# Image embedding written out in straight code, with a centred projection and its bias as a weight row

**Trace summary.** How to read it: one execution, slowest core, us unless ns; L and a number is a source line. 1 busy time by engine, 2 the same in 40 slices (tenths; PEclk the granted TensorE clock), 3 DMA queues, 4 the chain that set the end, 5 groups by cost and what they waited for, 6 DMA issues and landing times. The chain is left out here.

```text
span 1265.8 us, 35316 instructions
## 1 busy us (share of the span) xinstructions
PE 1058.9 (84%) x12843; PEld 1001.9 (79%) x12843; DVE 756.9 (60%) x2335; ACT 673.2 (53%) x1531; POOL 385.5 (30%) x388
## 2 busy tenths in 40 slices
PE   1398988157559999999997599993899999999998
PEld 0388988034449889898995599993899999999998
DVE  3276986866482655647456377775455555555554
ACT  3255664047382424243343266653677777777775
POOL 6777400330001211203122035555133223233232
PEclk9688999578599999999998699996899999999999
DMA  8865521231401334244344789972111111111110
GB/s 201 192 92 132 133 63 49 75 159 48 160 1 32 87 80 129 69 131 106 94 114 121 229 273 295 310 237 84 46 48 49 53 47 48 50 52 50 51 51 18
DMA packets 161294, 134.74 MB, mean 106 GB/s; under 512 B 77556, under 2 KB 150250, under 8 KB 160078
## 3 DMA queue, kind: packets, MB, share of 16 engines
q1 hardware_dynamic: 147166, 112.32, 33.0%
q0 software_dynamic: 10384, 17.49, 4.4%
q10 hardware_dynamic: 3600, 3.01, 0.9%
HBM read 90.07 MB, written 43.53 MB: 106 GB/s over the span
## 5 line engine op out<-in xcount | busy, mean ns | idle before, releaser
L2329 PE MATMUL ph<-zt,wc 64*128 64x128 f32 x3204 | 197.9, 273 | 1.8 <-ACT ht L2230 1.3
L2321 PE MATMUL py<-w2c,ht 64*128 64x192 f32 x2136 | 195.8, 327 | 1.0 <-DVE yb L2271 1.0
L2329 PEld LDWEIGHTS ph<-zt,wc 64*128 64x128 f32 x3204 | 194.8, 189 | 2.1 <-ACT zt L2224 2.1
L2209 POOL DMA_INDIRECT out_dram<-ob,xr x89 | 109.6, 1232 | 271.5 <-DVE ob L2275 267.5
L2230 ACT ACTIVATE ht<-ph,wc 128x128 f32<-128x128 f32 x534 | 158.0, 381 | 50.8 <-PE ph L2329 50.8
L2321 PEld LDWEIGHTS py<-w2c,ht 64*128 64x128 f32 x2136 | 174.8, 188 | 1.3 <-issue 1.3
L348 PE MATMUL ps_y<-wg,xt 128*112 128x192 f32 x672 | 126.6, 341 | 28.7 <-DVE yg L438 28.7
L348 PEld LDWEIGHTS ps_y<-wg,xt 128*112 128x112 f32 x672 | 113.3, 186 | 30.7 <-DVE yg L438 26.4
L1445 POOL TENSOR_TENSOR bd<-rr,mc 128x656 f32<-128x656 f32 x48 | 61.6, 1283 | 235.6 <-PE pb L1602 135.5
L2240 ACT COPY w2c<-w2e 128x1152 f32 x89 | 102.6, 1153 | 44.0 <-PE py L2321 43.7
L2269 DVE TENSOR_TENSOR yb<-py,b2e 128x192 f32<-128x192 f32 x89 | 31.9, 358 | 155.4 <-PE py L2321 155.4
(11 more groups left out here) (331 smaller groups left out, 1899.3 us busy)
## 6 DMA issues: line engine op xcount, KB each, us to landing
y<-yd SPq DMA_DIRECT2D x41, 384.0 KB, 4.9
gp<-kd SPq DMA_DIRECT2D x48, 246.0 KB, 2.8
xr<-xs SPq DMA_DIRECT2D x89, 98.0 KB, 1.9
yd<-yt SPq DMA_DIRECT2D x24, 336.0 KB, 3.1
hb<-h SPq DMA_DIRECT2D x41, 192.0 KB, 5.5
yd<-yt SPq DMA_DIRECT2D x20, 384.0 KB, 3.4
xg<-in_x SPq DMA_DIRECT2D x48, 112.0 KB
xg<-in_x SPq DMA_DIRECT2D x16, 294.0 KB
```

The source lines that it names most:

```text
L2209: pool.indirect_dma_start(out, bass.IndirectOffsetOnAxis(ap=xr[i % XB][:, ROW - 1:ROW].bitcast(I32), axis=0), ob[i % NB][:], None, bounds_ ...
L2321: m = pe.matmul(py[h][:], ht[i % NB][r, k, :], w2c[i % 2][r, k, :], start=(k == 0), stop=(k == FC - 1))
L2329: return pe.matmul(ph[c % 4][:, c // 4, :], wc[i % NB][r, f:f + 128], zt[i % NB][r, part, :], start=start, stop=stop, skip_group_check=True)
```

**Timings so far.**

| what | value |
|---|---|
| median of 3 runs | 1267.46 us (1266.25 to 1268.61) |
| profiled execution, its time | 1267.55 us |
| its span in the trace | 1265.8 us |
| TensorE busy | 1058.9 us (84%) |
| VectorE busy | 756.9 us (60%) |
| ScalarE busy | 673.2 us (53%) |
| GpSimd busy | 385.5 us (30%) |
| mean granted TensorE clock | 0.927 of full speed |
| first instruction of the text stage | 238.58 us |

**Reference program.**

```python
# x: (32, 3, 224, 224); patches of 16 x 16 x 3 = 768 values, 14 x 14 of them, dim 192
def _layernorm(x, gamma, beta):
    mu = jnp.mean(x, axis=-1, keepdims=True)
    var = jnp.mean(jnp.square(x - mu), axis=-1, keepdims=True)
    return (x - mu) * jax.lax.rsqrt(var + EPS) * gamma + beta
...
t = _layernorm(patches, ln1_g, ln1_b)          # over the 768 values of a patch
t = t @ W_proj + b_proj                        # 768 -> 192
t = _layernorm(t, ln2_g, ln2_b)
t = concat([cls_token, t]) + pos_embedding     # the image rows
# then text embedding, a state-space mixer with a convolution, and an expert layer on all 325 rows of 32 samples
```

**Modification.** The hardware loops become straight code. The first group is loaded as pieces of one image and one colour, in 8 and then 6 grid columns, from two queues, and each part has its own statistics and square root. The weight is centred over its 192 outputs, so that the projection has mean zero; the bias takes the place of the first row of the weight (the first value of each patch tile is set to 1, and the first row is taken from the others, since a normalised patch sums to zero). The second layernorm's statistics and its gain are taken straight from PSUM, and the pass that subtracted the mean is gone. Two columns share a PSUM bank and are taken together; one copy takes out a turned column instead of two. Group 1 is loaded ahead of the text tables and the positions; the variable table is made later in VectorE's stream, and statistics and scaling are spread over the pairs by a table. The mixer's table functions are split in two, with the second group of piece loads issued between them.

```diff
+        def piece(eng, g, b, c, lo, hi, arrived):
+            eng.dma_start(xg[g % 2][b:R:GB, c * PATCH:(c + 1) * PATCH, lo * PATCH:hi * PATCH],
+                          xv[g * GB + b][:, c, :, lo * PATCH:hi * PATCH]).then_inc(arrived, 16)
+
+        def first_rows():
+            return [(b, c) for b in BORDER for c in range(CH)]
 
...
-            def whole(g):
-                for b in BORDER:
-                    sp.dma_start(xg[g][b:R:GB, :, :].rearrange("r (c p) w -> r c (p w)", c=CH),
-                                 xv[g * GB + b].rearrange("h c p w -> h c (p w)")).then_inc(x_in[g % 2][0], 16)
...
+            for b, c in first_rows()[:BY_SP]:
+                piece(sp, 0, b, c, 0, FIRST, x_in[0])
+            for b, c in first_rows()[:BY_SP]:
+                piece(sp, 0, b, c, FIRST, GRID, x_rest[0])
+            for b in BORDER:
+                sp.dma_start(xg[1][b:R:GB, :, :].rearrange("r (c p) w -> r c (p w)", c=CH),
+                             xv[GB + b].rearrange("h c p w -> h c (p w)")).then_inc(x_in[1], 16)
...
-            whole(1)
             sp.wait_ge(tab, TAB_MADE)
             sp.dma_start(dr["var_tab"].rearrange("(p j) f -> p (j f)", p=128), vt[:].rearrange("p j f -> p (j f)")
                           ).then_inc(tab, 16)
             tables.store(sp)
             for g in range(2, NGRP):
-                for n, (lo, hi) in enumerate(PIECES):
+                for lo, hi, landed in ((0, FIRST, x_in), (FIRST, GRID, x_rest)):
                     sp.wait_ge(x_normed, GRID * (g - 2) + hi)
-                    for b in BORDER:
-                        for c in range(CH):
-                            sp.dma_start(xg[g % 2][b:R:GB, c * PATCH:(c + 1) * PATCH,
-                                                   lo * PATCH:hi * PATCH],
-                                         xv[g * GB + b][:, c, :, lo * PATCH:hi * PATCH]).then_inc(x_in[g % 2][n], 16)
+                    for b, c in first_rows():
+                        piece(sp, g, b, c, lo, hi, landed[g % 2])
...
         @block.scalar
         def _(act):
-            for n, name in enumerate(("x_txt", "itok_BS_0_4095")):
-                act.dma_start(idr[:, n, :], io[name]).then_inc(ids, 16)
+            tables.load(act)
             act.dma_start(wp[:, :, :, :].rearrange("p n c d -> p n (c d)"), wv).then_inc(w_in, 16)
             with nc.allow_non_contiguous_dma(reason="per-feature vectors of a few values"):
                 act.dma_start(g1[:], gv).then_inc(w_in, 16)
                 act.dma_start(b1[:], bv).then_inc(w_in, 16)
-            for tile, name in ((bias1, "L0_tok_b_proj"), (g2, "L0_tok_ln2_g"), (b2, "L0_tok_ln2_b")):
-                act.dma_start(tile[:], io[name].partition_broadcast(R)).then_inc(w_in, 16)
+            act.dma_start(bias1[:], io["L0_tok_b_proj"].unsqueeze(0)).then_inc(w_in, 16)
+            for b, c in first_rows()[BY_SP:]:
+                piece(act, 0, b, c, 0, FIRST, x_in[0])
+            tables.decays(act)
+            for b, c in first_rows()[BY_SP:]:
+                piece(act, 0, b, c, FIRST, GRID, x_rest[0])
+            for n, name in enumerate(("x_txt", "itok_BS_0_4095")):
+                act.dma_start(idr[:, n, :], io[name]).then_inc(ids, 16)
+            for tile, name in ((g2, "L0_tok_ln2_g"), (b2, "L0_tok_ln2_b")):
+                act.dma_start(tile[:], io[name].partition_broadcast(R)).then_inc(pos_in, 16)
             act.wait_ge(misc, 1)
             act.dma_start(h0.rearrange("(b t) d -> b t d", t=LP)[:, L:LP, :].rearrange("b t d -> b (t d)"),
                           zrow[:]).then_inc(misc, 16)
-
...
+            tables.exponentials(act)
...
+            def normalise(i):
+                g, w = divmod(i, GRID)
+                part = [n for n, (pg, lo, hi) in enumerate(PARTS1) if pg == g and lo <= w < hi][0]
+                act.wait_ge(x_rstd, part + 1)
+                x = xg[g % 2][:, :, w * PATCH:(w + 1) * PATCH]
+                shift, scale = nb[g % 2][:, w:w + 1], rs[g % 2][:, w:w + 1]
+                act.activation(xc[i % 2][:, 0, 1:PATCH], x[:, 0, 1:PATCH], ACT.Identity, bias=shift, scale=scale)
+                act.activation(xc[i % 2][:, 1:, :], x[:, 1:, :], ACT.Identity, bias=shift, scale=scale
                                ).then_inc(x_normed, 1)
 
-            def take(i, j):
+            def take(i):
                 act.wait_ge(turned, i + 1)
-                act.wait_ge(projected, i + 1)
-                act.copy(xt[j][:, 0:3, :], ps_t[j][0][:])
-                act.copy(xt[j][:, 3:6, :], ps_t[j][1][:]).then_inc(turned_out, 1)
-
-            act.sem_inc(projected, 2)
+                if i >= 2:
+                    act.wait_ge(projected, i - 1)
+                act.copy(xt[i % 2][:, :, :].rearrange("p (a k) r -> p a (k r)", a=2), ps_t[i % 2]).then_inc(turned_out, 1)
+
             def root_y(n, lo=0, hi=GRID):
...
-            def project(i, j):
-                pe.wait_ge(turned_out, i + 3)
-                pe.wait_ge(y_taken, i + 1)
+            def project(i):
+                n = i // 2
+                pe.wait_ge(turned_out, i + 1)
+                if n >= 2 and i % 2 == 0:
+                    pe.wait_ge(y_taken, i - 2)
                 for k in range(KC):
-                    m = pe.matmul(ps_y[j][:], xt[j][:, k, :], wg[:, k, :], start=(k == 0), stop=(k == KC - 1))
+                    m = pe.matmul(ps_y[n % 2][:, i % 2, :], xt[i % 2][:, k, :], wg[:, k, :], start=(k == 0),
+                                  stop=(k == KC - 1))
                 m.then_inc(projected, 1)
...
+            def y_take(n):
+                dve.wait_ge(projected, 2 * n + 2)
+                for j in range(2):
+                    g, w = divmod(2 * n + j, GRID)
+                    dve.tensor_tensor(yg[g % NY][:, w, 0:D], ps_y[n % 2][:, j, :], g2[:], ALU.mult)
+                    dve.bn_stats(sty[:, w, :], ps_y[n % 2][:, j, :]).then_inc(y_taken, 1)
...
-            def y_take(g, w, j):
-                i = g * GRID + w
-                dve.wait_ge(projected, i + 3)
-                dve.tensor_tensor(y_col(g, w), ps_y[j][:], bias1[:], ALU.add).then_inc(y_taken, 1)
...
-            def scale_mul(g, w, n):
-                for a in range(n):
-                    r = y_col(g, w + a)
-                    dve.scalar_tensor_tensor(out=r, in0=r, scalar=muy[:, bass.ds(w + a, 1)], in1=g2[:],
-                                             op0=ALU.subtract, op1=ALU.mult).then_inc(y_mid, 1)
-
-            def scale_add(g, w, n):
-                for a in range(n):
-                    dve.wait_ge(y_mid, g * GRID + w + a + 1)
...
+            def scale_rows(g, lo, hi):
+                for w in range(lo, hi):
+                    r = yg[g % NY][:, w, 0:D]
+                    dve.scalar_tensor_tensor(out=r, in0=r, scalar=rsy[:, w:w + 1], in1=pos[:, w, :],
                                              op0=ALU.mult, op1=ALU.add).then_inc(y_scaled, 1)
...
+                for w in range(lo, hi):
+                    dve.wait_ge(y_scaled, g * GRID + w + 1)
+                    dve.bn_stats(yg[g % NY][:, w, D:HR], yg[g % NY][:, w, 0:D]).then_inc(row_done, 1)
+
+            def weights():
+                dve.wait_ge(w_in, 16 * W_LOADS)
+                for k in range(KC):
+                    c, n = k // 2, k % 2
+                    t = dve.tensor_scalar(wg[:, k, :], wp[:, n, c, :], g1[:, n, c:c + 1], None, ALU.mult)
+                link(t)
+                link(dve.tensor_reduce(wm[:, :], wg[:, :, :], AX.X, ALU.add))
+                link(dve.tensor_scalar(wm[:, :], wm[:, :], 1.0 / D, None, ALU.mult))
+                dve.tensor_tensor(wg[:, :, :], wg[:, :, :], wm[:, :].unsqueeze(2).to_broadcast([128, KC, D]), ALU.subtract
+                                  ).then_inc(w_ready, 1)
+                dve.wait_ge(bias_mm, 1)
+                link(dve.tensor_tensor(bias1[:], bias1[:], ps_b[:], ALU.add))
+                link(dve.tensor_reduce(bm[:], bias1[:], AX.X, ALU.add))
+                link(dve.tensor_scalar(bm[:], bm[:], 1.0 / D, None, ALU.mult))
+                link(dve.tensor_scalar(bias1[:], bias1[:], bm[:, 0:1], None, ALU.subtract))
+                dve.wait_ge(w_sum, 1)
+                link(dve.tensor_tensor(wg[:, :, :], wg[:, :, :], ps_w.unsqueeze(1).to_broadcast([128, KC, D]),
+                                       ALU.subtract))
+                dve.tensor_copy(wg[0:1, 0, :], bias1[:]).then_inc(w_ready, 1)
...
+            def variable_table():
+                dve.wait_ge(tab, COLS_IN)
+                dve.tensor_copy(vt[:, :, NF:NF + 4], vcol[:].rearrange("p n j -> p j n")).then_inc(tab, 1)
+                dve.tensor_copy(vt[:, :, NF + 4:NF + 6].bitcast(I32), vint[:].rearrange("p n j -> p j n")).then_inc(tab, 1)
...
+            HALF = GRID // 2
+            weights()
+            dve.wait_ge(x_in[0], 16 * GB * CH)
+            x_stats(0, 0, FIRST)
+            x_moments(0)
+            x_scales(0)
             dve.wait_ge(ids, IDS_IN)
```

(255 more changed lines are left out.)

90 lines of the change are left out of this document (19 added, 71 removed).

**Effect.** Run time went up by 1.6%.

The changed kernel took 1288.95 us (median of 4 runs, 1287.54 to 1291.32), the kernel before 1268.03 us beside it: a ratio of 1.0165, 95% interval 1.0138 to 1.0191, so 20.9 us slower. The profiled execution's span is 1285.9 us against 1265.8.

A forecast was written before the change was run, and what follows sets the result against it. Image stage bound first by loads (SyncE's pieces, 0.86 us each), then by TensorE at 2.53 us a column; group 2 landing near 130 instead of 119.36 makes it 11 us later, plus 1 for restart: 1279 us, range 1256 to 1292.

The forecast's parts named there:

- The first projection is taken no sooner: Image stage start: first take waits for position rows behind group 1, about 62 us; four projections done instead of two, 5 us gained.
- The table is made at about 74 us, the pieces start near 87, group 2 is complete near 130: SyncE's loads: late variable table holds SyncE; pieces start near 87 instead of 75.72, group 2 complete near 130 instead of 119.36.
- After that landing the stage takes as long as before: Image stage, from group 2's landing to the last image store: about the same as before, 118.4 us.
- The restart: TensorE in the image stage: 1 us added to the 11 us by which the stage was to be later.
- What is lighter on VectorE: After group 2's landing: four statistics columns a pair, 1.01 us each, exceed TensorE's 5.06 us sometimes; shorter tail roughly offsets that.
- The way to the other side: Image stage: SyncE not held, group 2 landed by 119 us, no bubbles; ends some 13 us earlier, 1254 us; chance of faster 0.20.

**Why the prediction was right, and what it missed.**

The main cause of the loss is the place of the variable table. In the changed kernel VectorE makes it after the fourth pair of columns instead of ahead of the first, and SyncE, which works its list in order, stands 14.4 us in front of its store, which leaves at 76.55 us instead of 43.23. The mixer tables and then the 96 picture pieces of groups 2 and 3 are behind that store in the list, so the pieces begin at 91.30 us instead of 75.72 and group 2 is complete at 135.41 us instead of 119.36. Of the 33 us by which the store moved, only 15.6 reach the pieces, since before the change SyncE stood 16.4 us at the mixer tables instead, until 60.16. With the table made early again, and nothing else, the kernel took 1275.8 us instead of 1289.0; with the table late and nothing else, the old kernel took 1284.4 us instead of 1269.0.

Point by point:

- *The first projection is taken no sooner, because it waits for position rows that are issued behind group 1.* Predicted about 62 us, measured 63.96 against 64.70 before. The start that was rebuilt to be earlier is spent there: VectorE waits 10.92 us for the last of those loads.
- *The table is made at about 74 us, the pieces start near 87, group 2 is complete near 130.* Measured 76.55, 91.30 and 135.41. The step is right, and the links came 2.6, 4.3 and 5.4 us later than said. By the trace the pieces are bound by their issue: 96 in 83.74 us, 0.87 us each, while the DMA engines were busy for 0.57 of the time between 100 and 180 us. The Trainium skill ("DMA: Bandwidth & Descriptors", section "Issuing engines are not separate DMA queues") says that issuing from several engines only saves the time to initiate, usually small beside the transfer. The trace does not agree for these pieces: 48 of them took 42 us to issue, and the group was complete 2 us after the last. No run issued them from two engines.
- *After that landing the stage takes as long as before, 118.4 us to the last image store, plus 1 us for TensorE's restart.* Measured 122.4 us (from 135.41 to 257.83, the end of the last image store). The term was mis-sized by 4 us, and that it came so close is luck, for it hid large ones that nearly cancel. The restart adds nothing: behind that landing the first twelve matmul records took 4.15 us here and 4.18 before. By TensorE's timelines 24 columns had been projected at the landing, against 20 before, which is worth 10.1 us at 2.53 us a column, and the tail behind TensorE's last matmul is 3.2 us shorter. Against that, TensorE's first matmul comes 4.6 us later after the landing, and from there to its last matmul it loses 24.7 us to idle time and slow restarts instead of 12.0. Most of that loss is a new stall, and the prediction did not have its mechanism.
- *The new stall.* ScalarE's list has a square root for each part of the first layernorm ahead of that part's first column, and VectorE finishes the moments for it too late; ScalarE stands at the root, and TensorE gets no normalised column. With SyncE sending the pictures ahead of the tables, all in time, TensorE still stood 25.0 us in four such gaps, ScalarE 32.3 us at the roots (6.73, 5.75, 12.09, 7.69), and the kernel took 1275.9 us. With the statistics also one pair of columns sooner, their wait for the pictures split in two, and the roots left where they were, the gaps fell to 9.0 us and the time to 1255.5. With the roots moved by as much as the statistics, the gaps stayed (25.2 us) and the time was 1281.7: the distance between the moments and the root counts, not where both stand. The Trainium skill ("PSUM — Partial Sum Buffer", section "Engine vs sequencer instructions") calls the queues of ScalarE and VectorE strict FIFO. The trace of the kernel with the roots moved agrees: ScalarE stood 11.59 us at a root, and a column of the part in work, which needed nothing from that root, was normalised only behind it.
- *What is lighter on VectorE (the removed pass, the merged evictions) shows in the tail, and its pairs with four columns of statistics give about that back.* This part was too low, and the loss covered it. With the pictures first and the stall mostly gone, the rewritten stage ended at 224.74 us, 13.8 us ahead of the old one: 10.7 us of it at TensorE's last matmul (212.12 against 222.81), the rest in the tail. How much of it is the removed pass was not run by itself. The last matmuls of the kernel before, of the changed one and of the one with both repairs, in this order:

```profile
217.01 5.80 PE L348 MATMUL ps_y<-wg,xt 128*112 128x192 f32 x24 [3.55 <-DVE yg L438]
...
241.98 4.07 PE L353 MATMUL ps_y<-wg,xt 128*112 128x192 f32 x24
...
208.05 4.07 PE L356 MATMUL ps_y<-wg,xt 128*112 128x192 f32 x24
```

- *The way to the other side: SyncE is not held and there are no bubbles behind it, 1254 us.* With the pictures ahead of the tables and the statistics earlier the kernel took 1255.5 us. The price was right, in part by luck, since 9.0 us of gaps were left in that run; that two separate repairs were needed was not seen, and SyncE set free alone gave 1275.8 us with the early table and 1275.9 us with the pictures first.

So the outcome, 1288.95 us against 1279 predicted, was 10 us above the middle and inside the range (1256 to 1292). 5 us of the miss are the later landing, and 3 us the term behind it (4 us measured, 1 us allowed for); the rest, under 2 us, is within the spread of the runs of either kernel.

**What to carry to other kernels.**

When a small piece of work moves down one engine's list, look up who waits for it and what stands behind that waiter: here two copies of 0.2 us, moved from 39.6 to 76.2 us, held SyncE and with it 96 loads, and cost 13 to 15 us. In an engine that works in order, a wait belongs where its producer is already done: here moving producer and waiter together left 25 us of gaps as they were, and moving the producer, with its own wait for the pictures split in two, gave 20 us. After a rewrite, add up the idle time ahead of each engine's first instruction of a new part: here a gap of 3 to 11 us at every part's boundary came from the order of the lists and not from the work per column, which kept its 2.53 us.

**What the runs showed of the hardware that was not expected.**

TensorE comes back slowly after a gap of some us, which adds to the price of each stall. In the changed kernel it stood 11.33 us until 140.39; the next twelve matmul records took 4.15 us instead of the 2.12 of steady state, and the granted clock from 140.4 to 144.4 us was 0.50, the lower of its two levels (1.2 and 2.4 GHz), where stretches without a gap show 1.00. In the fastest kernel (pictures ahead of the tables, statistics earlier, 1255.5 us) the restart was slow behind a gap of 3.95 us and also behind one of 4.04 us, but in the second it showed later: six turns still took 0.80 us, and only the twelve matmul records behind them took 3.85 us. Behind a gap of 1.01 us there was nothing of the kind (0.80 and 2.17 us). One view of the changed kernel and one of the fastest (stretch in us, its length, busy us of TensorE, of its weight loads, of VectorE, ScalarE and GpSimd, the granted clock, DMA share and GB/s):

```profile
140.40:144.40 4.00, 4.00 (x13) 3.76 (x14) 4.00 (x12) 0.00 (x0) 3.08 (x4) 0.50 0.67 157
...
109.00:113.30 4.30, 4.29 (x18) 4.05 (x19) 0.00 (x0) 3.57 (x6) 1.50 (x3) 0.61 0.42 123
```
